# A recommender's last tile: layer 4 with features on partitions and sums in quarters, and one weight split in two pieces through PSUM

### What does this kernel compute?

```python
fm = emb_table[arange(26)[None, :], cat_idx]                  # 512 x 26 x 128
h = relu(dense_x @ Wd1 + bd1); h = relu(h @ Wd2 + bd2)        # 13 -> 512 -> 256
dense = relu(h @ Wdf + bdf)                                   # 128
Z = concatenate([fm, dense[:, None, :]], axis=1)              # 27 x 128 per row
S = einsum('bie,bje->bij', Z, Z)
x = concatenate([S[:, iu, ju], dense], axis=-1)               # 351 pairs + 128
x = relu(x @ Wt1 + bt1)                                       # 1024
x = relu(x @ Wt2 + bt2)                                       # 1024
x = relu(x @ Wt3 + bt3)                                       # 512
x = relu(x @ Wt4 + bt4)                                       # 256
return sigmoid(x @ Wo + bo)                                   # 512 x 1
```

### Which lines change?

In the last tile the products of layer 4 swap their operands: the weights are the stationary operand, so that the 256 features come out on partitions, in two banks of 128 columns of batch. Bias and ReLU become one operation per half (one on ACT, one on DVE), and the product with Wo becomes two matmuls with one output partition. The second half of layer 3's sums is drained, transposed and passed through ReLU in two quarters. The logits of the first three tiles are turned before the last tile's layer 3, with a sigmoid and a store of their own. In the first tile, the last split of w3 becomes two splits of 512 columns, each copied to PSUM by ACT and subtracted from there by DVE, as the earlier ones are.

```diff
--- before.py
+++ after.py
@@ -73,8 +73,7 @@
 WHOLE_SPLITS = LOADS_12 - 1
 SPLITS = [(name, k, 0, TOP[1]) for name, k in LOADS[:WHOLE_SPLITS]]
 SPLITS += [("w2", M1 - 1, h * 512, 512) for h in range(2)]
-SPLITS += [("w3", k, 0, 512) for k in range(6)]
-SPLITS += [("w3", 6, 0, 1024)]
+SPLITS += [("w3", k, 0, 512) for k in range(M2)]
 SPLITS_1 = 1 + SPLITS.index(("w1", 2, 0, TOP[1]))
 SPLITS_H0, SPLITS_H1 = WHOLE_SPLITS + 4, WHOLE_SPLITS + 8
 
@@ -85,7 +84,7 @@
 
 COLS = {}
 _at = 0
-for _name, _n in (("bd1", 4), ("bd2", 2), ("bdf", 1), ("bo", 1)):
+for _name, _n in (("bd1", 4), ("bd2", 2), ("bdf", 1), ("bo", 1), ("bt4", 2), ("Wo", 2)):
     COLS[_name] = _at
     _at += _n
 N_SMALL = _at
@@ -154,7 +153,9 @@
         a3 = sb("a3", [P, M3, P])
         z4 = sb("z4", [P, 2, TOP[4]])
         logits = sb("logits", [P, P])
-        probs = sb("probs", [TILES, P])
+        probs = sb("probs", [TILES - 1, P])
+        last_probs = sb("last_probs", [1, P])
+        a4 = sb("a4", [P, 2, P])
         table_warm = sb("table_warm", [P, 1])
 
         with ExitStack() as start:
@@ -203,7 +204,6 @@
         bot_out = sem("bot_out")
         pre_ready = sem("pre_ready")
         pre_out = sem("pre_out")
-        w_hi = sem("w_hi")
         w_lo = sem("w_lo")
         ft_ready = sem("ft_ready")
         zt_act = sem("zt_act")
@@ -225,6 +225,8 @@
         raw_ready = sem("raw_ready")
         turned = sem("turned")
         a3_ready = sem("a3_ready")
+        a4_act = sem("a4_act")
+        a4_dve = sem("a4_dve")
         l4_ready = sem("l4_ready")
         z4_ready = sem("z4_ready")
         logits_ready = sem("logits_ready")
@@ -239,9 +241,9 @@
 
             return mp[:, (SUMS * t + i) % 2, :]
 
-        def layer_4_sums(t):
-
-            return (tp if t < TILES - 1 else mp)[:, 1, 0:TOP[4]]
+        def last_turned(k0, k1):
+
+            return tp[:, 1, 0:P] if k0 == 2 else tp[:, 0, (k0 % 3) * P:(k0 % 3 + k1 - k0) * P]
 
         def pairs_by_chunk(c0, c1):
 
@@ -268,15 +270,15 @@
 
             name, k, c, size = SPLITS[n]
             if name == "w1":
-                return [w[0:PC, k, :] for w in (w1, w1h, w1l)]
+                return [w[0:PC, k, :] for w in (w1, w1l)]
             if name == "w2":
-                return [w[:, k, c:c + size] for w in (w2, w2h, w2l)]
-            return [w[:, k:k + size // 512, :].rearrange("p k n -> p (k n)") for w in (w3, w3h, w3l)]
+                return [w[:, k, c:c + size] for w in (w2, w2l)]
+            return [w[:, k, :] for w in (w3, w3l)]
 
         def split_bank(n):
 
             if n >= WHOLE_SPLITS:
-                return mp[:, 1 if n < SPLITS_H0 else 0, :]
+                return mp[:, 0 if SPLITS_H0 <= n < SPLITS_H1 else 1, :]
             rows_of = PC if SPLITS[n][0] == "w1" else P
             return tp[:].rearrange("p k n -> p (k n)")[0:rows_of, :]
 
@@ -320,9 +322,12 @@
             sp.wait_ge(rows_sem, 16)
             sp.wait_ge(w_in[len(LOADS) - 1], 16)
             sp.dma_start(w4[:].rearrange("p k n -> p (k n)"), wt4).then_inc(w4_in, 16)
+            rows_out = out.rearrange("(t p) c -> t (p c)", p=P)
             sp.wait_ge(probs_ready, 1)
-            sp.dma_start(out.rearrange("(t p) c -> t (p c)", p=P), probs[:]).then_inc(out_done, 16)
-            sp.wait_ge(out_done, 16)
+            sp.dma_start(rows_out[0:TILES - 1, :], probs[:]).then_inc(out_done, 16)
+            sp.wait_ge(probs_ready, 2)
+            sp.dma_start(rows_out[TILES - 1:TILES, :], last_probs[:]).then_inc(out_done, 16)
+            sp.wait_ge(out_done, 32)
 
         @block.gpsimd
         def _(pool):
@@ -489,7 +494,7 @@
                 if t == 0:
                     pe.wait_ge(w_lo, SPLITS_H1)
                 for n in range(PRODUCTS_3):
-                    if t == 0 and n == 3 * SPLITS[-1][1]:
+                    if t == 0 and n == 3 * SPLITS[SPLITS_H1][1]:
                         pe.wait_ge(w_lo, len(SPLITS))
                     for g in FEATURES_3[t].get(n, ()):
                         transpose_features(t + 1, g)
@@ -517,6 +522,7 @@
                                 turn(t, 3)
                             if half == 1 and h == 1 and n == LAST_TURN:
                                 last_turn(t, 0)
+                                last_turn(t, 1)
                             k, part = 4 * half + n // 3, n % 3
                             if h == 0 and n == 0:
                                 pe.wait_ge(a2_hi, 2 * t + half + 1)
@@ -528,26 +534,43 @@
                         if half == 1:
                             last.then_inc(l3_ready, 1)
 
-            def last_turn(t, h):
-
-                pe.wait_ge(raw_ready, TURNS * t + 4 + h + 1)
-                for c in range(2):
-                    last = pe.transpose(tp[:, h, c * P:(c + 1) * P], raw[:, 0, (2 * h + c) * P:(2 * h + c + 1) * P], ident[:])
-                last.then_inc(turned, 1)
+            def last_turn(t, k):
+
+                pe.wait_ge(raw_ready, TURNS * t + 4 + (1 if k < 2 else k))
+                pe.transpose(last_turned(k, k + 1), raw[:, 0, k * P:(k + 1) * P], ident[:]).then_inc(turned, 1)
 
             def layer_4(t):
 
                 if t == 0:
                     pe.wait_ge(w4_in, 16)
                 for k in range(M3):
-                    if t < TILES - 1 and k == 0:
+                    if k == 0:
                         pe.wait_ge(a3_ready, t + 1)
-                    if t == TILES - 1 and k == 2:
-                        last_turn(t, 1)
-                    if t == TILES - 1 and k % 2 == 0:
-                        pe.wait_ge(a3_ready, t + 1 + k // 2)
-                    last = pe.matmul(layer_4_sums(t), a3[:, k, :], w4[:, k, :], start=(k == 0), stop=(k == M3 - 1))
+                    last = pe.matmul(tp[:, 1, 0:TOP[4]], a3[:, k, :], w4[:, k, :], start=(k == 0), stop=(k == M3 - 1))
                 last.then_inc(l4_ready, 1)
+
+            def last_layer_4(t):
+
+                for k in range(M3):
+                    pe.wait_ge(a3_ready, t + (1 if k < 2 else k))
+                    for m in range(2):
+                        last = pe.matmul(mp[:, m, 0:P], w4[:, k, m * P:(m + 1) * P], a3[:, k, :], start=(k == 0), stop=(k == M3 - 1))
+                        if k == M3 - 1:
+                            last.then_inc(l4_ready, 1)
+                        if k < 2 and m == 1 - k:
+                            last_turn(t, 2 + k)
+
+            def turn_logits():
+
+                pe.wait_ge(logits_ready, TILES - 1)
+                pe.transpose(gp[:, 0, 0:P], logits[:], ident[:]).then_inc(logits_turned, 1)
+
+            def last_logits():
+
+                for m in range(2):
+                    pe.wait_ge(a4_act if m == 0 else a4_dve, 1)
+                    last = pe.matmul(gp[0:1, 1, 0:P], sm[:, COLS["Wo"] + m:COLS["Wo"] + m + 1], a4[:, m, :], start=(m == 0), stop=(m == 1))
+                last.then_inc(logits_turned, 1)
 
             def keep_warm(n):
 
@@ -591,10 +614,10 @@
             t = TILES - 1
             layer_1(t)
             layer_2(t)
+            turn_logits()
             last_layer_3(t)
-            layer_4(t)
-            pe.wait_ge(logits_ready, TILES)
-            pe.transpose(mp[:, 0, 0:P], logits[:], ident[:]).then_inc(logits_turned, 1)
+            last_layer_4(t)
+            last_logits()
 
         @block.scalar
         def _(sc):
@@ -608,7 +631,7 @@
                 else:
                     weights, high = [w[:, k:k + 2, :].rearrange("p k n -> p (k n)") for w in (w3, w3h)]
                 sc.wait_ge(w_in[n], 16)
-                sc.copy(high, weights).then_inc(w_hi, 1)
+                sc.copy(high, weights)
 
             def middle_part(n):
 
@@ -617,6 +640,8 @@
                     sc.wait_ge(raw_ready, 2)
                 if n == SPLITS_H0:
                     sc.wait_ge(raw_ready, 3)
+                if n == SPLITS_H1:
+                    sc.wait_ge(raw_ready, 4)
                 sc.copy(split_bank(n).bitcast(F32R), split_weights(n)[0]).then_inc(w_mid, 1)
 
             def split_hi(n):
@@ -660,7 +685,11 @@
 
             def sigmoid():
                 sc.wait_ge(logits_turned, 1)
-                sc.activation(probs[:], mp[0:TILES, 0, 0:P], ACT.Sigmoid, bias=sm[0:TILES, COLS["bo"]:COLS["bo"] + 1]).then_inc(probs_ready, 1)
+                sc.activation(probs[:], gp[0:TILES - 1, 0, 0:P], ACT.Sigmoid, bias=sm[0:TILES - 1, COLS["bo"]:COLS["bo"] + 1]).then_inc(probs_ready, 1)
+
+            def last_sigmoid():
+                sc.wait_ge(logits_turned, 2)
+                sc.activation(last_probs[:], gp[0:1, 1, 0:P], ACT.Sigmoid, bias=sm[0:1, COLS["bo"]:COLS["bo"] + 1]).then_inc(probs_ready, 1)
 
             sc.wait_ge(ident_made, 2)
             sc.activation(table_warm[:], ident[:, 0:1], ACT.Sigmoid)
@@ -723,18 +752,25 @@
                         if g % 2 == 0:
                             features(t + 1, g)
                     if n == TURN_2B:
+                        if t == 0:
+                            middle_part(SPLITS_H1)
```

(40 more changed lines are left out.)

### Where does the old version spend its time?

How to read it: one execution, slowest core, us unless ns; L and a number is a source line. 1 busy time by engine, 2 the same in 40 slices (tenths; PEclk the granted TensorE clock), 3 DMA queues, 4 the chain that set the end, 5 groups by cost and what they waited for, 6 DMA issues and landing times.

```text
span 174.1 us, 3885 instructions
## 1 busy us (share of the span) xinstructions
PE 160.9 (92%) x1691; PEld 115.2 (66%) x1691; DVE 72.2 (41%) x139; ACT 63.1 (36%) x108; POOL 99.9 (57%) x111
## 2 busy tenths in 40 slices
PE   2999999767799999799999999999999999999983
PEld 1334364423577877578777887778877877788971
DVE  5005267954747456373413045254122453411311
ACT  3377597835657665123202031411112230201110
POOL 3777777777777777777777777777776000000000
PEclk9999999999999999999999999999999999999999
DMA  3899756645897652122122212221222000000000
GB/s 53 299 362 308 186 157 178 182 166 177 270 362 246 186 168 63 46 49 60 45 64 45 64 45 64 45 59 50 58 51 57 7 0 0 0 4 0 0 0 0
DMA packets 6674, 18.18 MB, mean 104 GB/s; under 512 B 2309, under 2 KB 2441, under 8 KB 6530
## 3 DMA queue, kind: packets, MB, share of 16 engines
q1 hardware_dynamic: 3330, 11.12, 19.5%
q0 software_dynamic: 3328, 6.82, 15.2%
HBM read 17.93 MB, written 0.00 MB: 103 GB/s over the span
## 4 chain that ended last, share of the span: by engine, by line
PE 69%; DMA 23%; issue 3%; ACT 1%; DVE 1%; POOL 1%; SPq 0%; DVEq 0%
PE mp L483 26%; DMA w<-in_wt 20%; PE mp L450 10%; PE mp L508 9%; PE tp L458 5%; PE gp L409 5%; PE gp L399 5%; PE gp L526 3%; PE tp L549 3%; DMA rows<-in_emb,row_of 2%; PE mp L549 1%; DMA idx<-in_cat_idx 1%; PE gp L421 1%; ACT w2h L611 1%; POOL rows L344 1%
## 5 line engine op out<-in xcount | busy, mean ns | idle before, releaser
L344 POOL DMA_INDIRECT rows<-in_emb,row_of x104 | 99.0, 952 | 33.2 <-issue 30.8
L483 PE MATMUL mp<-w2l,a1h 128*128 128x512 f32 x64 | 26.8, 418 | 0.0
L483 PE MATMUL mp<-w2h,a1h 128*128 128x512 f32 x64 | 26.2, 409 | 0.0
L483 PE MATMUL mp<-w2h,a1l 128*128 128x512 f32 x64 | 25.5, 398 | 0.0
L399 PE MATMUL gp<-ident,rows 128*128 128x128 f32 x104 | 16.7, 275 | 3.4 <-DMA rows<-in_emb,row_of 3.4
L399 PEld LDWEIGHTS gp<-ident,rows 128*128 128x128 f32 x104 | 12.8, 140 | 9.6 <-DMA rows<-in_emb,row_of 5.5
L635 ACT COPY zt<-gp 128x512 f32<-128x512 f32 x16 | 9.4, 586 | 26.3 <-PE gp L399 26.2
L409 PEld LDWEIGHTS gp<-zt 128*32 128x32 f32 x1024 | 11.3, 110 | 8.1 <-issue 7.6
L815 DVE TENSOR_TENSOR raw<-mp,bc 128x512 f32<-128x512 f32 x8 | 5.5, 692 | 26.1 <-PE mp L483 26.1
L409 PE MATMUL gp<-zt 128*32 128x27 f32 x1024 | 13.5, 195 | 1.7 <-DVE zt L783 1.0
L483 PEld LDWEIGHTS mp<-w2h,a1l 128*128 128x128 f32 x64 | 12.1, 189 | 2.9 <-DVE a1l L809 0.9
(11 more groups left out here) (85 smaller groups left out, 242.5 us busy)
## 6 DMA issues: line engine op xcount, KB each, us to landing
w<-in_wt SPq DMA_DIRECT2D x13, 512.0 KB, 4.7
rows<-in_emb,row_of POOLq DMA_INDIRECT x104, 3.0
w<-in_wt SPq DMA_DIRECT2D x3, 468.0 KB
bc<-in_rows SPq DMA_DIRECT2D x1, 1024.0 KB, 6.2
wd_sb<-in_wd SPq DMA_DIRECT2D x1, 512.0 KB, 3.5
w1d<-in_wt SPq DMA_DIRECT2D x1, 512.0 KB, 6.6
bt<-in_rows SPq DMA_DIRECT2D x1, 512.0 KB, 9.3
wdf_sb<-in_wdf SPq DMA_DIRECT2D x1, 128.0 KB, 3.0
```

Source lines behind the costliest of these rows:

```text
L344: pool.indirect_dma_start(out=rows[:, n % RING, :], out_offset=None, in_=emb.rearrange("c v e -> (c v) e"), in_offset=bass.IndirectOffsetO ...
L483: last = pe.matmul(sums_of(t, 2 + h), a[:, k, :], w[:, k, cols], start=(k == 0 and part == 0), stop=(k == M1 - 1 and part == 2))
```

### How fast was the old version?

| | |
|---|---|
| median of three runs | 175.69 us (174.68 to 175.73) |
| profiled execution, its own time | 175.87 us |
| its span | 174.1 us |
| TensorE matmul busy | 160.9 us, 92% of the span |
| VectorE, ScalarE, GpSimd busy | 41%, 36%, 57% |
| granted TensorE clock | full in all 40 slices of the span |
| an indirect gather on GpSimd | 104 of them, 952 ns on average, 3.0 us (median) from issue to landing |

### Faster or slower?

Run time went down by 1.0%.

| | before | after |
|---|---|---|
| first comparison, medians | 175.70 us (4 runs) | 173.86 us (4 runs) |
| ratio, 95% interval | | 0.9895 [0.9863, 0.9928] |
| the same two kernels again, medians | 174.83 us (18 runs) | 173.65 us (12 runs) |
| ratio, 95% interval | | 0.9939 [0.9916, 0.9962] |
| span of the first profiled execution | 174.1 us | 171.6 us |

The change makes the kernel faster, by 1.1% in the first comparison and by 0.6%, 1.07 us by the ratio, in the larger one. One of the four first runs of the change, 176.96 us, was slow: the ratio leaves it out, and the median of the other three is 173.49 us. The runs of one kernel scatter by about a microsecond: those of before in the second comparison lie between 174.29 and 175.34.

The account below looks back on a forecast made before the run. Something other than TensorE's rate was taken to set the time: steps in series at the end, a stall for a gather in the first tile. 175.69 - 1.5 - 1.0 = 173.2 us, range 172.3 to 174.4.

Parts of the forecast that it names:

- 1.5 us from the tail: End of the kernel, last drain to store: 1.65 us less, minus about 0.1 for the transpose moved ahead of layer 3.
- 1.0 us from the first tile: First tile: TensorE's 1.00 us stall for a gather was expected to vanish with the split through PSUM, saving 1.0 us.
- A gain of over 1%: Whole kernel: faster by over 1% was given a chance of 0.75, within 1% 0.22, slower 0.03.
- The steps up to the last ReLU of layer 3: Tail: quarter drains done near 168.55, transpose to 168.96, then a ReLU of one quarter, about 0.3 us.
- the last two products, 0.45 us: Tail, layer 4 after the last quarter's ReLU: two products were to take 0.45 us.
- The product with Wo: Tail, after layer 4's bias and ReLU: put at 0.35 us, before the sigmoid.
- the step by which TensorE's stall of 1.00 us comes from the subtraction and vanishes with it: First tile: gather issued at 67.42 landed after 4.06 us, median 3.0; without the SBUF subtraction the 1.00 us stall goes.
- A subtraction with two operands in SBUF does hold GpSimd's gathers: First tile: a gather beside the 1,024-column subtraction took 1.52 us, others 0.95; splits with one PSUM operand stretched none.

### Why the prediction came out near, and where its terms were off

The main cause of the gain is the tail, that is what the change does behind the last sums of layer 3. With the new tail and the old subtraction of 1,024 columns in the first tile (the old split) the kernel took 173.76 us against 175.17 (ratio 0.9936 [0.9908, 0.9964]), and a second time 0.9945 [0.9923, 0.9966]; the whole change, on the chip of that second time, came to 0.9939 [0.9916, 0.9962]. The traces say the same: the stretch from the start of the last drain of layer 3's sums to the issue of the store fell from 4.52 to 3.45 us, 1.07 us. And so does every execution that was profiled. From the transposes of the last tile's last rows, here before and after, to the end of the span

```profile
136.50 0.38 PE L399 MATMUL gp<-ident,rows 128*128 128x128 f32 x2
```

```profile
135.06 0.44 PE L404 MATMUL gp<-ident,rows 128*128 128x128 f32 x2
```

it took 37.56 to 37.60 us in four traces with the old tail, whatever the split, and 36.48 to 36.52 us in six with the new one (37.05 with the new layer 4 but the last half of layer 3's sums in one piece). What else sets these executions apart lies ahead of that point.

The prediction was 173.2 us, as 1.5 us from the tail and 1.0 us from the first tile; 173.86 was measured at first. Both terms were too large. That the total came so near is in part luck: it was counted from 175.69 us for the kernel before, which took 174.67 to 175.17 in three later comparisons on three chips. A gain of over 1% was given three chances in four; the larger comparison puts it at 0.6%.

**The tail: 1.5 us forecast, 1.07 measured.** The steps up to the last ReLU of layer 3 were right: forecast 1.30 us after the drain's start, measured 1.32 (166.62 to 167.94). What failed is the next term, "the last two products, 0.45 us". It counted the products of the last quarter alone. The chain of waits of the changed kernel shows TensorE busy, not waiting, with those of both quarters (start, duration, what):

```profile
167.52 0.11 PE tp L540
167.63 0.98 PE mp L557 x8
168.61 0.02 issue
168.63 0.38 ACT a L772
169.01 0.04 issue
169.06 0.61 PE gp L572 x4
```

Each product of layer 4 runs as two passes of about 0.12 us. The eight that the chain counts took 0.98 us without a gap: the last product of the second quarter, both of the third, and the first of the fourth. The other of the fourth ended 0.22 us later. So from the last ReLU's end at 167.94 to the last sums at 168.83 it took 0.89 us instead of 0.45. The product with Wo is two matmuls of two passes, 0.61 us in the chain, 0.46 of them behind DVE's end, where 0.35 had been put. That is the missing half microsecond. (The forecast's steps add up to 2.80 us, a store at 170.76; it put the store at 170.85 without a step for the other 0.09.)

**Why quarters help at all.** With the last half in one piece, the features still on partitions, drain to store took 4.02 us and the ratio to before was 0.9973 [0.9950, 0.9997]. TensorE then started its last eight passes at 168.17, 1.61 us behind the drain's start and 0.06 us behind the end of the ReLU of both quarters (167.73 + 0.38). With quarters the first four of them begin 1.07 us behind the drain's start (at 167.69), while the last quarter is still on ACT. The drains and ReLUs don't get shorter in sum by this (0.49 us for two pieces of 128 columns, 0.42 for one of 256); TensorE's work gets an earlier start.

**The first tile: 1.0 us forecast, not told from nothing.** What failed is the step by which TensorE's stall of 1.00 us comes from the subtraction and vanishes with it. TensorE waited for the 52nd of the 104 gathers. The one that the subtraction held, 1.52 us from 69.93 on, is the 54th and fetches rows of the next tile; the 52nd had left GpSimd at 68.37 (67.42 + 0.95), a microsecond before the subtraction began, and no run shows that the subtraction made it land late. The stall did not vanish either. In the changed kernel's profile TensorE came 0.73 us earlier, at 69.79, and still waited 0.76 us; in a second profile of it TensorE came at 68.66 and waited 1.43 us. Both times the gather's landing, 3.03 and 2.62 us after its start, set when TensorE went on. With the old split and the new tail TensorE went on at 70.11 and 70.62 in two profiles, so 71.52 is the mark of one execution. That one took 175.87 us; three of the four runs of before beside it took 175.69 to 175.73, but the median of 31 in a later comparison was 175.17. The two smaller splits through PSUM alone, with the old tail, moved the time by -0.28 us (0.9984 [0.9957, 1.0011]); moving the old subtraction behind the wait moved it by nothing (1.0001 [0.9974, 1.0028]), although TensorE went on at 70.64 us there.

**What was right about the first tile.** A subtraction with two operands in SBUF does hold GpSimd's gathers, and one with an operand in PSUM does not. Seven meetings in the traces fit one line, the hold being the subtraction's end minus the gather's start, less 0.11 to 0.13 us (a gather alone takes 0.94):

| kernel | subtraction ends | gather starts | difference | gather over 0.94 |
|---|---|---|---|---|
| before | 70.64 | 69.93 | 0.71 | 0.58 |
| new tail, old split | 69.77 | 68.58 | 1.19 | 1.06 |
| the same, a second profile | 69.53 | 68.56 | 0.97 | 0.84 |
| old tail, split in two pieces, both in SBUF | 67.60 | 67.26 | 0.34 | 0.21 |
| old tail, old subtraction moved later | 72.67 | 72.31 | 0.36 | 0.23 |
| changed, one of 2,048 columns added | 88.51 | 87.33 | 1.18 | 1.07 |
| changed, three of 1,024 added (first) | 87.47 | 87.35 | 0.12 | 0.00 |

The last split is not the only operation that does this. In the first three tiles both kernels multiply layer 4's ReLU by Wo on DVE, 256 columns with both operands in SBUF; four gathers that met it took 1.12 to 1.20 us, two of them in the kernel with the split alone, and lie on the same line.

A gather that had begun first was not held: in the kernel before, the one from 68.67 to 69.62 ran on past the subtraction's start at 69.42. The Trainium skill has this in "SBUF — State Buffer", section "SBUF: two separate sides": DVE and GpSimd share a pair of SBUF ports as an exclusive lock, taken by a DVE operation with two SBUF inputs when GpSimd reads SBUF, and whoever starts first keeps it for the whole instruction. The table's holds of up to 1.07 us, and the gather that began first, agree with it. But a gather under way did not block DVE: the subtraction that began at 69.42, inside a gather, took the 1.22 us that it takes elsewhere, and the one of 2,048 columns, which began at 86.23 inside a gather from 86.08 to 87.02, took 2.28 us, as the steps from 0.68 us for 512 columns to 1.22 for 1,024 lead one to expect.

**A hold has its price, at the tile's last gather.** With one added subtraction of 2,048 columns, the held gather took 2.01 us, all later gathers came about 1.05 us late, and TensorE waited 0.84 us at the last gather of that tile; the ratio to before went from 0.9939 to 0.9989 (on another chip). It was the hold and not DVE's time: three subtractions of 1,024 columns at the same place, 3.73 us of DVE, held no gather, and the ratio stayed at 0.9925. GpSimd's 26 gathers, one every 1.25 us, take 32.5 us a tile, and TensorE comes to the last transposes of a tile every 32.5 us too (71.52 and 104.03 before). In the second profile of the changed kernel TensorE took up the last transposes of each of the four tiles 2.65 to 2.80 us after the start of that tile's last gather, after waits of 0.56 and 1.43 us in the first two: TensorE followed right behind the queue, with no slack in which a late queue could catch up. Where TensorE is itself late, a hold can cost nothing: in the profile of before, the one of 0.58 us was followed by no wait at 104.03.

**What stays open.** It is open why the old split, which held a gather by 0.84 and 1.06 us in two profiles of the new tail with it and was followed by up to 0.83 us of wait there, costs only 0 to 0.34 us in the comparisons. The hold depends on a phase that differs from execution to execution, and runs of every kernel scatter by up to a microsecond, with the new split too (173.23 to 174.07 in eleven of the twelve runs of the change). What sets the slower executions is not shown: both profiles of the change, at 173.36 and 173.29 us, are of its faster ones. Nor is it shown what made the gather of 4.06 us land late: with such subtractions near it, it landed after 2.76, 3.16 and 3.25 us in three other profiles.

### What carries over to other kernels?

A wait that one profile shows is worth that much only in executions like it: see how that execution stands in its kernel's spread before the wait enters a sum. At the end of a program, count the engine time of all that is queued behind the last arrival, not only the last piece; cutting the last pieces finer pays as long as it starts that queue sooner. Where a software queue and the main engine need the same time per tile, a delay of the queue is paid later, at its last arrival in the tile, as far as the main engine is not late itself. And before a wait is put down to a held transfer, see that it is the same transfer that is waited for.

### What did the runs show of the hardware that was not expected?

A plain fp32 subtraction on DVE, not a copy, is enough to stop an indirect gather: 0.94 became 2.01 us beside one of 2,048 columns, while in the changed kernel, whose weight splits all have an operand in PSUM, no gather between 5 and 72 us took over 0.95. When both started within 0.01 us, with the old split in two pieces, the gather was not held and the subtraction took 0.73 us instead of 0.68. And operations of nearly the queue's own period can fall in step with it: three subtractions of 1.24 us beside gathers every 1.25 us held none.
